# State-space stage: the sum over states as accumulating transposes, and a quarter of the units with one state's input from TensorE

## What was changed

The sum over states becomes 8 transposes a unit (`is_transpose=True`, `start=False`), with the slices of `h` as weights, which add up in `psy` with tokens on the partitions; the term with `Dp` has its operands swapped. So the gate is multiplied in that layout (`z`, `z3`, `yT`), and new pieces Y turn the gated chunk back for the output product. In units 3 and 7 of each chunk one of the two state inputs comes from TensorE, as a product of the turned step input `dxT` (pieces E) with a diagonal that holds B (`bdiag`, pieces U and P), into a third bank of `pbx`. In those units VectorE's product covers one state. `pdx` has one buffer where it had two, `h` five where it had six, and the output products of the last group's first three chunks stand together ahead of the last unit's sums.

```diff
-    HB, DB = 6, 4
+    HB, DB = 5, 4
     LP = S + KC - 1
+    TQ = (3, 7)
+    NTQ, NTT = len(TQ), GT // P
+    NV = [CQ - (nq in TQ) for nq in range(NQ)]
+    BX = [sum(NV[:nq]) for nq in range(NQ)]
+    LEAD = 3
...
         PE_AT = {"Z": (32, 33, 34, 35), "T": (4, 7), "O": (69, 70, 72, 73), "X": (10, 11, 13, 15), "V": (12, 14, 16, 18),
-                 "B": (22,), "D": (25, 28, 29, 30)}
-        ACT_AT = {"N": (6, 6, 9, 9), "T": (9, 12), "X": (15, 16, 18, 20), "V": (17, 19, 21, 23), "S": (24,), "B": (27,),
-                  "D": (30, 33, 34, 35), "L": (30, 36), "Z": (37, 38, 39, 40), "G": (41,), "I": (33, 41, 47, 55)}
-        POOL_AT = {"A": (28, 35, 36, 37), "M": (29, 37, 43, 51)}
+                 "B": (22,), "W": (35,), "D": (25, 28, 29, 30), "U": (26,), "Y": (44, 52, 60, 68), "E": (29, 37, 45, 53)}
+        ACT_AT = {"N": (6, 6, 9, 9), "T": (9, 12), "X": (15, 16, 18, 20), "V": (17, 19, 21, 23), "S": (24,), "B": (27,), "U": (31,),
+                  "D": (30, 33, 34, 35), "L": (30, 36), "Z": (37, 38, 39, 40), "W": (40,), "G": (41,), "Y": (49, 57, 65, 73), "I": (35, 43, 51, 59),
+                  "E": (34, 42, 50, 58), "P": (31, 38)}
+        POOL_AT = {"A": (28, 35, 36, 37), "M": (28, 36, 43, 51)}
         DVE_AT = {"O": (71, 72, 74, 75)}
-        YS, YZ, LAST = 5, 3, 5
+        YS, YZ = 5, 3
...
+                    elif name == "Z":
+                        s = pe_takes(pe, name, g, r)
+                        for k in range(KD):
+                            mm = pe.matmul(psw[:, s, 0:DZ], xnT[:, k, r * P:(r + 1) * P], win[:, k, DI:DI + DZ], start=(k == 0), stop=(k == KD - 1))
+                    elif name == "W":
+                        s = pe_takes(pe, name, g, r)
+                        for t in range(NTT):
+                            for k in range(KD):
+                                mm = pe.matmul(psw[:, s, t * P:(t + 1) * P], xnT[:, k, t * P:(t + 1) * P], win[:, k, DI + DZ:2 * DI],
+                                               start=(k == 0), stop=(k == KD - 1))
+                    elif name == "U":
+                        taken(pe, "B", g, 0)
+                        s, W = pe_takes(pe, name, g, r), DTR + 2 * NST
+                        for t in range(NTT):
+                            mm = pe.transpose(psw[:, s, t * W:(t + 1) * W], dbc[:, t * P:(t + 1) * P], ident[0:W, 0:W])
+                    elif name == "E":
+                        pe.wait_ge(sem("dx"), NCH * g + r + 1)
+                        s = pe_takes(pe, name, g, r)
+                        for t in range(NTT):
+                            mm = pe.transpose(psw[:, s, t * P:(t + 1) * P], dx[:, t * P:(t + 1) * P], ident[:, :])
+                    elif name == "Y":
+                        pe.wait_ge(sem("gated"), NCH * g + r + 1)
+                        s = pe_takes(pe, name, g, r)
+                        for t in range(NTT):
+                            mm = pe.transpose(psw[:, s, t * P:(t + 1) * P], yT[:, t, :], ident[:, :])
...
+                def turned_inputs(u):
+                    g, k, q = u // NU, u // NQ, TQ.index(u % NQ)
+                    pe.wait_ge(sem("dxT"), k + 1)
+                    pe.wait_ge(sem("bdiag"), NTQ * g + q + 1)
+                    if NTQ * k + q:
+                        pe.wait_ge(sem("scan"), u - (TQ[q] - TQ[q - 1]) % NQ + 1)
+                    for t in range(NTT):
+                        mm = pe.matmul(pbx[:, CQ, t * P:(t + 1) * P], dxT[:, t, :], bdiag[:, q, t, :], start=True, stop=True)
+                    mm.then_inc(sem("tx"), 1)
+
                 def summed(g, i):
                     u, c, nq = NU * g + i, i // NQ, i % NQ
                     k = NCH * g + c
-                    if nq == 0 and k >= 2:
-                        pe.wait_ge(sem("sums_out"), k - 1)
+                    if nq == 0:
+                        if k >= 2:
+                            pe.wait_ge(sem("sums_out"), k - 1)
+                        pe.wait_ge(sem("ddiag"), NCH)
+                        for t in range(NTT):
+                            pe.matmul(psy[:, k % 2, t, :], xc[:, g % 2, c, t * P:(t + 1) * P], ddiag[:, c, :], start=(t == 0), stop=False)
                     pe.wait_ge(sem("hc"), u + 1)
-                    if nq == 0:
-                        pe.wait_ge(sem("ddiag"), NCH)
-                        pe.matmul(psy[:, k % 2, :], ddiag[:, c, :], xc[:, g % 2, c, :], start=True, stop=False)
                     for j in range(CQ):
-                        mm = pe.matmul(psy[:, k % 2, :], ident[:, :], h[:, u % HB, j, :], start=False,
-                                       stop=(nq == NQ - 1 and j == CQ - 1))
+                        for t in range(NTT):
+                            mm = pe.matmul(psy[:, k % 2, t, :], h[:, u % HB, j, t * P:(t + 1) * P], ident[:, :], is_transpose=True, start=False,
+                                           stop=(nq == NQ - 1 and j == CQ - 1 and t == NTT - 1))
                     mm.then_inc(sem("h_free"), 1)
...
+                            mm = pe.transpose(pbx[:, 0, t * P:(t + 1) * P], yT[:, t, :], ident[:, :])
+                        mm.then_inc(sem("last_turned"), 1)
+                        pe.wait_ge(sem("last_copied"), 1)
...
+                        if (i + LEAD) % NQ in TQ:
+                            turned_inputs(NU * g + i + LEAD)
                         for n, q, r in due(PE_AT, g, i):
                             piece(n, q, r)
+                        if g == NG - 1 and i == NU - 1:
+                            for c in range(NCH - 1):
+                                last_output(c)
                         summed(g, i)
-                        if g == NG - 1 and i % NQ == LAST and i >= NQ:
-                            last_output(i // NQ - 1)
                 last_output(NCH - 1)
...
                         a.wait_ge(sem("dx"), k + 1)
-                        if k >= 2:
-                            a.wait_ge(sem("scan"), NQ * (k - 1))
-                        a.activation(pdx[:, k % 2, :], dx[:, :], ACT.Copy).then_inc(sem("pdx"), 1)
+                        if k:
+                            a.wait_ge(sem("bx"), NQ * k)
+                        a.activation(pdx[:, :], dx[:, :], ACT.Copy).then_inc(sem("pdx"), 1)
+                    elif name == "U":
+                        s = reader_takes(a, name, g, r)
+                        W, step = DTR + 2 * NST, CQ * (TQ[1] - TQ[0])
+                        first = CQ * TQ[0] + CQ - 1
+                        cols = psw[:, s, 0:NTT * W].rearrange("p (t w) -> p t w", w=W)[:, :, DTR:DTR + NTQ * step].rearrange("p t (q n) -> p t q n", q=NTQ)
+                        a.activation(BT[:, :, :, None], cols[:, :, :, first:first + 1], ACT.Copy).then_inc(sem("psw_free", s), 1)
+                        taken(a, name, g, r)
+                    elif name == "P":
+                        if g:
+                            a.wait_ge(sem("tx"), NTQ * (NCH * g - 1) + r + 1)
+                        for t in range(NTT):
+                            ins = a.activation(bdiag[:, r, t, :], ident[:, :], ACT.Copy, scale=BT[:, t, r:r + 1])
+                        ins.then_inc(sem("bdiag"), 1)
+                    elif name == "E":
+                        k = NCH * g + r
+                        s = reader_takes(a, name, g, r)
+                        if k:
+                            a.wait_ge(sem("tx"), NTQ * k)
+                        a.activation(dxT[:, :, :].rearrange("p t n -> p (t n)"), psw[:, s, :], ACT.Copy).then_inc(sem("psw_free", s), 1)
+                        taken(a, name, g, r)
+                        a.sem_inc(sem("dxT"), 1)
+                    elif name == "Y":
+                        s = reader_takes(a, name, g, r)
+                        if g and r == 0:
+                            reader_takes(a, "O", g - 1, 3)
+                        a.activation(yz[:, r, :], psw[:, s, :], ACT.Copy).then_inc(sem("psw_free", s), 1)
...
-                    g, c = k // NCH, k % NCH
                     a.wait_ge(sem("h_free"), NQ * (k + 1))
-                    if g and c == 0:
-                        reader_takes(a, "O", g - 1, 3)
-                    a.activation(yz[:, c, :], psy[:, k % 2, :], ACT.Copy).then_inc(sem("sums_out"), 1)
+                    if k:
+                        reader_takes(a, "Y", (k - 1) // NCH, (k - 1) % NCH)
+                    a.activation(yT[:, :, :], psy[:, k % 2], ACT.Copy).then_inc(sem("sums_out"), 1)
...
+                piece("Y", NG - 1, NCH - 2)
+                a.wait_ge(sem("last_turned"), 1)
+                a.activation(yz[:, NCH - 1, :], pbx[:, 0, :], ACT.Copy).then_inc(sem("last_copied"), 1)
...
+                        reader_takes(q, "E", (k - 1) // NCH, (k - 1) % NCH)
...
+                    zc = z3[:, :, :] if c == NCH - 1 else z[:, :, c * P:(c + 1) * P]
+                    q.tensor_tensor(yT[:, :, :], yT[:, :, :], zc, ALU.mult).then_inc(sem("gated"), 1)
...
+                    q = pbx[:, CQ - NV[nq]:2 * CQ - NV[nq]]
                     if c == 0:
```

(85 more changed lines are left out.)

## The program it belongs to

```python
def _L0_attn_ref(x, W_in, conv_w, conv_b, W_x, W_dt, b_dt, A_log, Dp, W_out):
    xc, z = jnp.split(x @ W_in.T, 2, axis=-1)
    xc = silu(causal_depthwise_conv(xc, conv_w) + conv_b)    # 4 taps
    delta, Bm, Cm = split(xc @ W_x.T)                        # 64, 16, 16 columns
    delta = jax.nn.softplus(delta @ W_dt.T + b_dt)
    deltaA = jnp.exp(delta[..., None] * -jnp.exp(A_log))
    BX = delta[..., None] * Bm[:, :, None, :] * xc[..., None]
    hs = h[l] = deltaA[l] * h[l - 1] + BX[l]                 # a scan along the sequence
    y = jnp.einsum('bldn,bln->bld', hs, Cm) + Dp * xc
    return y * jax.nn.silu(z) @ W_out.T
```

## The kernel as it stood

| | us |
|---|---|
| median of three runs | 2223.44 |
| profiled execution, its own time | 2226.85 |
| its span | 2225.2 |
| of it busy: TensorE / VectorE / ScalarE / GpSimd | 1764.6 / 1538.4 / 1057.0 / 1245.6 |
| in 400 to 440 us: TensorE / VectorE / ScalarE / GpSimd | 35.46 / 39.17 / 28.42 / 31.27 |
| in 440 to 480 us: the same | 33.90 / 38.08 / 33.48 / 32.93 |
| in 480 to 520 us: the same | 38.33 / 39.07 / 18.01 / 27.75 |
| in 760 to 800 us: the same | 25.30 / 39.17 / 12.77 / 28.77 |

### Its profile

How to read it: one execution, slowest core, us unless ns; L and a number is a source line. 1 busy time by engine, 2 the same in 40 slices (tenths; PEclk the granted TensorE clock), 3 DMA queues, 4 the chain that set the end, 5 groups by cost and what they waited for, 6 DMA issues and landing times. The chain is left out here.

```text
span 2225.2 us, 37054 instructions
## 1 busy us (share of the span) xinstructions
PE 1764.6 (79%) x10540; PEld 1196.3 (54%) x10541; DVE 1538.4 (69%) x3360; ACT 1057.0 (48%) x3013; POOL 1245.6 (56%) x999
## 2 busy tenths in 40 slices
PE   7788868989898778899968999979755899999000
PEld 6366633343433243577736878746532699998000
DVE  7699929999999979333356777758689544445633
ACT  1577637676757423333236777645314444443000
POOL 2588617777778730588704555446400466664776
PEclk9699989999999988899989999979976799999555
DMA  9121023211203025599631111000050599997333
GB/s 295 42 98 57 8 68 120 93 60 58 95 28 125 0 78 157 153 298 296 112 113 30 35 31 34 16 21 2 10 194 1 199 337 343 338 339 263 114 114 103
DMA packets 163769, 271.40 MB, mean 122 GB/s; under 512 B 28690, under 2 KB 97780, under 8 KB 162676
## 3 DMA queue, kind: packets, MB, share of 16 engines
q1 hardware_dynamic: 103028, 173.97, 23.6%
q0 software_dynamic: 30464, 68.19, 11.2%
q10 hardware_dynamic: 30144, 27.62, 3.6%
HBM read 218.17 MB, written 51.53 MB: 121 GB/s over the span
## 5 line engine op out<-in xcount | busy, mean ns | idle before, releaser
L1009 POOL TENSOR_TENSOR b_h<-b_h,b_bcb 128x1024 f32<-128x1024 f32 x128 | 301.6, 2357 | 115.4 <-DVE b_h L1074 115.0
L1586 POOL DMA_INDIRECT m1x_xb<-scratch_xn,m_tok x192 | 182.9, 953 | 260.1 <-issue 153.6
L1074 DVE TENSOR_TENSOR_SCAN b_h<-b_dA,b_pbx 128x1024 f32<-128x1024 f32 x128 | 292.6, 2286 | 4.4
L822 PE MATMUL b_psy<-b_h,ident 128*128 128x512 f32 x512 | 246.9, 611 | 56.0 <-POOL b_h L1009 56.0
L1633 PE MATMUL m1x_psh<-m1x_xe,m1x_w 128*128 128x128 f32 x1536 | 204.7, 277 | 0.0
L822 PEld LDWEIGHTS b_psy<-b_h,ident 128*128 128x128 f32 x512 | 93.4, 192 | 191.6 <-POOL b_h L1009 104.6
L1961 POOL TENSOR_TENSOR x_s<-x_s,x_rs 128x1024 f32<-128x1024 f32 x64 | 121.1, 1893 | 126.7 <-DVE x_rs L2127 126.7
L956 ACT ACTIVATE b_dA<-b_delta,b_A 128x504 f32<-128x504 f32 x256 | 166.1, 705 | 52.4 <-DVE b_h L1074 49.9
L1633 PEld LDWEIGHTS m1x_psh<-m1x_xe,m1x_w 128*128 128x128 f32 x1536 | 188.4, 193 | 0.1
L1775 DVE TENSOR_TENSOR m1x_hT<-m1x_sg,m1x_psh 128x128 f32<-128x128 f32 x192 | 55.0, 287 | 186.0 <-ACT m1x_sg L1721 186.0
L1068 DVE TENSOR_TENSOR b_pbx<-b_pdx,b_bcb 128x1024 f32<-128x1024 f32 x128 | 157.7, 1232 | 20.5 <-ACT b_pdx L939 13.8
(11 more groups left out here) (456 smaller groups left out, 4223.5 us busy)
## 6 DMA issues: line engine op xcount, KB each, us to landing
m1x_w<-in_m_w SPq DMA_DIRECT2D x192, 256.0 KB
b_bcb<-scratch_bc_rows SPq DMA_DIRECT2D x64, 512.0 KB, 4.7
scratch_y<-m1x_yb ACTq DMA_DIRECT2D x192, 128.0 KB
m_w<-in_m_w SPq DMA_DIRECT2D x64, 368.0 KB, 3.9
a_c<-in_ctxT SPq DMA_DIRECT2D x16, 512.0 KB, 4.4
m_w<-in_m_w SPq DMA_DIRECT2D x64, 128.0 KB, 4.0
x_area<-in_ctxT SPq DMA_DIRECT2D x32, 256.0 KB
m_w2all<-in_m_w SPq DMA_DIRECT2D x1, 8192.0 KB, 25.3
```

Source lines behind the costliest of these rows:

```text
L822: mm = pe.matmul(psy[:, k % 2, :], ident[:, :], h[:, u % HB, j, :], start=False, stop=(nq == NQ - 1 and j == CQ - 1))
L1009: q.tensor_tensor(hs, hs, bcb[:, 1, CQ * nq:CQ * nq + CQ], ALU.mult).then_inc(sem("hc"), 1)
L1074: v.tensor_tensor_scan(h[:, u % HB].rearrange("p j n -> p (j n)"), dA[:, u % DB].rearrange("p j n -> p (j n)"), pbx[:, :, :].rearrange("p ...
L1586: g.indirect_dma_start(out=xb[:, j, :], out_offset=None, in_=xn, in_offset=bass.IndirectOffsetOnAxis(ap=tok[:, b:b + 1], axis=0)).then_inc ...
```

## A guess before measuring

The prediction took VectorE to set the pace in the state-space stage. Its terms, -17.7 us (products) + 7 (start) + 5 (end) = -5.7 us, gave 2217.5 us, with a range from 2208 to 2228 us.

## Timing with the edit

Change in run time: +1.4%.

The changed kernel takes 2256.34 us, the median of 7 runs (2252.59 to 2264.27), against 2225.51 us for the kernel before (8 runs, 2220.78 to 2229.07). The ratio is 1.0142, with a 95% interval from 1.0125 to 1.0159: slower by 31 us, where 2217.5 us was forecast, 6 us less than the first runs of the kernel before. The profiled execution took 2258.27 us, its span is 2256.6 us.

A forecast was written before the change was run, and what follows sets the result against it.

The forecast's parts named there:

- VectorE sets the pace, and the halved products save 17.7 us: State-space stage: 32 of VectorE's 128 products shrink from 1024 to 512 elements, saving 0.55 us each, 17.7 us in all.
- TensorE gets lighter, which is worth nothing by itself: TensorE: state sums go from 246.9 to about 138 us, new input products add some 34 us; worth nothing by itself.
- The start costs 7 us, by the copy's later place behind decays and bias steps: First group: VectorE can't start until the step input's copy, with exponentials, bias steps, a copy and the diagonal ahead: about 7 us.
- The end costs 5 us, by output products ahead of the last sums and by the turned result: Stage end: twelve output products before the last sums, some 3.5 us not hidden; turning and copying the result, about 1.5 us.
- The copy costs something at the start only: With one buffer, the step input's copy moves from unit 1 to unit 3 in ScalarE's order; priced at the start, about 7 us.
- If ScalarE makes the kernel slower, it is where two groups meet, since it is busiest there: ScalarE, busy 33.48 of 40 us there, gets about 5 more; delays of 4 us in each of three groups would give 2229 us.

## Review

### Why the prediction was wrong

The main cause of the slower kernel is that the copy of the step input came too late at the chunk bounds: with its second bank lost, it was put at a late place in ScalarE's order, behind pieces that were not done in time. VectorE waited 27.1 us for that copy at ten chunk bounds where it had not waited at all before. Putting the copy one unit earlier and first in its slot, with everything else of the change kept, took those waits to 2.5 us and the time from 2256.34 to 2230.59 us. Doing only this part to the kernel before (one bank, the copy at the late places) gave 23.7 us of the same waits and 2249.55 us. In the changed kernel's trace the copy never waits for the bank itself, so it is the late place that costs the time, and the one bank is what speaks against its old place: there ScalarE would stand still until the chunk's last product has ended. With the copy earlier ScalarE did stand still for the bank, six times and for 9.6 us in sum, and VectorE waited after none of these. Two banks with the late places were not run.

The ledger of the stage, on VectorE from its first product to the last statistics: 476.6 us before (334.39 to 811.01), 500.7 after (340.14 to 840.79), so 24.0 more. The products give -17.1, the chunk bounds +27.1, the waits for output products +9.7 (2.7 to 12.4), the end +5.2 (0.6 to 4.4 and 1.2 to 2.6): 24.9, within 1 us of the measured 24.0. The first product began 5.8 us later in the profiled execution, and what follows the stage was 1.6 us longer.

The forecast was 2217.5 us, with a range from 2208 to 2228. Its own terms, taken from 2223.44 us, give 2217.7, and 32 times its 0.55 us are 17.6 and not 17.7; neither slip matters here. Its steps, one by one:

- **VectorE sets the pace, and the halved products save 17.7 us.** Right: 32 products at 698 ns (0.68 us forecast), 17.1 us saved (157.7 us of products before, 140.6 after).
- **TensorE gets lighter, which is worth nothing by itself.** Right in kind. The state sums took 160.4 us (138 forecast, 246.9 before) and the new input products 45.0 (34 forecast); VectorE never waited for these inputs. Two things that came with it were not in the forecast: TensorE's granted clock went down, and output products that VectorE waits for took up to twice as long (below).
- **The start costs 7 us, by the copy's later place behind decays and bias steps.** Near. From ScalarE's copy of the B and C rows to the first product it was 17.3 us, and 10.2 before; but in the profiled execution that copy came earlier, so the first product began 5.8 us later. With the copy earlier, the first wait fell by 5.6 us.
- **The end costs 5 us, by output products ahead of the last sums and by the turned result.** Right: 5.2 us, 3.8 of them ahead of the last gate and 1.4 for the turned result.
- **The copy costs something at the start only.** This is the step that failed. With two banks it could be made any time in the chunk before; with one it may begin only when the chunk's last product is done and must end within the scan that follows, 2.29 us, of which the copy itself takes 0.59. The forecast saw the move but its sum priced it for the first chunk alone; the ten later waits cost 27.1 us. At six of these bounds ScalarE's program had something ahead of the copy that waits for TensorE: the next group's convolution (waits of 4.84, 4.65 and 4.65 us on VectorE) and the copy of the B and C rows (2.1 us each, three times). At the other four ScalarE simply had too much ahead of the copy: bias steps and decays where two groups meet (1.33, 1.69 and 2.02 us), and the gate and decays once (1.64 us). These four add up to 6.7 us, the six to 20.4.
- **If ScalarE makes the kernel slower, it is where two groups meet, since it is busiest there.** The engine was right, the place and the reason only for a small part. Where two groups meet the copy was late by 5.0 us in sum over three groups, as forecast in kind, where the forecast had 4 us in each. But 22.1 of the 27.1 us stood elsewhere. The largest of these waits stood between the second and the third chunk, in a stretch (400 to 440 us) where ScalarE was busy for 24.42 of 40 us. It was not short of time there; it stood in line behind a wait. The price given, 2229 us, was 27 us under what was measured.
- **The waits for the output products were left out.** The product now needs the last chunk turned back and copied, and that copy stands in ScalarE's order behind the next group's normed rows, their turning and the gate: the waits grew by 9.7 us. TensorE stood for 4.4 us waiting for that copy, and in two groups the first output product then took 3.75 us, against 1.89 before, at half the granted clock, which is another 3.7 us. With that copy one unit earlier as well as the step input's, the waits fell to 6.9 us, from 13.0 with the step input's copy alone, 2.2 us of it because the products happened to run at a higher clock. But the step input came late by 4.0 us in sum again, and the time was 2229.34 us against 2230.59, not resolved.

Why one bank at all? The stage declares eight arrays' worth of 512 f32 values per partition: two for the step input, two for the inputs, two for the sums, two for the pieces. So the third bank of the inputs was taken from one of the others. The Trainium skill, in "PSUM — Partial Sum Buffer", section "Specifications (TRN2)", gives 8 banks of 2 KiB per partition, which is what both kernels use up; no run here tried for a ninth.

With the new layout alone (no inputs from TensorE, two banks for the step input and its copy at the old places) the kernel took 2239.36 us, 1.0064 of before. With the step input's copy in its early place, the whole change stood at 1.0024 of before: its 17.1 us pay for the longer start and end and the output waits, and no more. For that kernel the stage was 477.7 us long. With both copies early, the step input's and the turned-back output's, the stage was 475.0 us, 1.6 less than before, and the first wait 2.5 us longer, while the median was 5.4 us over that of before (2229.34 against 2223.94; by the ratio of 1.0020 it is 4.4, with an interval from 1.6 to 7.3). Where the rest of this lies stays open: the one profiled execution, with a span of 2225.6 against 2225.2 us, doesn't show it.

### What to carry to other kernels

When a buffer goes from two copies to one, its refill gets a window: from the last reader of the old content to the first of the new. Work out that window for every turn, not for the first alone, and then read what stands ahead of the refill in its engine's program; a piece there that waits for a third engine can put that wait on the path, even where the engine is busy for little more than half of the time. Before giving up such a change, move the refill to the front: here that was one edit to a table, and worth 26 us of the 31 lost.

### What the runs showed of the hardware

TensorE's granted clock was lower in the kernels with transposes, though TensorE was busy for less of the time than before. Stretches of 360 to 720 us, in this order: the kernel before, the kernel before with one bank for the step input, the new layout alone, the changed kernel (busy us of TensorE, weight loads, VectorE, ScalarE, GpSimd; then the clock, the share of DMA and GB/s):

```profile
360.00:720.00 360.00, 320.39 (x768) 138.76 (x768) 348.78 (x208) 240.37 (x344) 275.74 (x135) 1.00 0.21 71
```

```profile
360.00:720.00 360.00, 307.50 (x713) 129.47 (x712) 327.59 (x194) 228.64 (x328) 257.26 (x125) 0.98 0.21 71
```

```profile
360.00:720.00 360.00, 279.22 (x1306) 192.12 (x1305) 342.76 (x203) 244.96 (x360) 272.29 (x133) 0.85 0.21 71
```

```profile
360.00:720.00 360.00, 285.90 (x1470) 206.89 (x1471) 314.71 (x193) 245.02 (x374) 256.87 (x125) 0.88 0.20 67
```

With the 512-column sums the stretch ran at the upper level (2.4 GHz) all the time, or nearly; with transposes the mean was 0.85 and 0.88 of it, a mixture of both levels. No run separates what in the new sums does it, the transposes or the gaps between them. The bias product of 64 rows (twice 512 columns) took 667 ns per instruction before and 791 ns after, and the output product 379 and 425 ns.

Part of that was on the path, since VectorE waits for the first output product of a group. In the changed kernel that product ran at the lower level (1.2 GHz), after 3 us in which TensorE was busy for 0.94:

```profile
487.17 3.75 PE L845 MATMUL b_psw<-b_wout,b_yz 128*128 128x256 f32 x8 [2.22 <-ACT b_yz L1022]
```

```profile
484.00:487.00 3.00, 0.94 (x8) 0.70 (x7) 1.92 (x1) 2.97 (x5) 3.00 (x2) 0.78 0.00 0
487.00:491.00 4.00, 3.83 (x10) 3.04 (x11) 0.05 (x1) 2.53 (x3) 2.65 (x2) 0.50 0.00 0
```

The same product of the kernel before, at a granted clock of 1.00:

```profile
473.48 1.89 PE L809 MATMUL b_psw<-b_wout,b_yz 128*128 128x256 f32 x8
```

VectorE's wait of 5.04 us ended with that product, so 1.86 us of it are the lower clock. It is 3.7 of the 9.7 us by which these waits grew in the changed kernel, and 5.0 of the 5.9 us with the new layout alone.

An accumulating f32 transpose of 128x128 took 308 ns on average and 160.4 us for 1024, one per 0.157 us; the older, plain ones ran at one per 0.134 us (25.0 us for 186); both are averages over stretches of either clock level. The Trainium skill, in "TensorE: Matmul & The Clock Gate", section "Part 4: PE-mode transpose", gives about 275 ns for a bf16 one inside a kernel; the f32 ones measured here are somewhat longer.
